# A four-layer graph network kernel: an edge pass whose sort scatter, list words and dense parts move, and wide products between layers

## What was changed

In the edge pass GpSimd issues the sort's scatter behind the last column of the second group and no longer behind its fourth. TensorE reads the words of the first group in the first unit of each half tile, and clears the sums only when it adds the first column. The seven dense masks stand one column later in VectorE's order, the first of them five columns later; six of the seven takings of sums stand one column later, and that of the second unit two columns earlier. The weights of the next layer are fetched by SyncE at its end and not by ScalarE at its start, and ScalarE's load of the table waits for the first list. In the layer turn the residual and the bias of four tiles are added by one product each instead of four; the marks and the bias rows for that are cleared by GpSimd and loaded in nine small transfers.

```diff
@@ edge_pass, SyncE
                     turns(sp, body)
+                    if fetch is not None:
+                        fetch_layer(sp, m, k, *fetch)
@@ edge_pass, GpSimd
-                                if sorting and (q, j) == (1, 3):
+                                if sorting and (q, j) == (1, S - 1):
                                     pool.wait_ge(m["evicted"], i + 1)
@@ edge_pass, TensorE
                         pe.sem_inc(read[q], 1)
-
+                        return loaded
+
+                    def clear_sums(i, q):
                         pe.wait_ge(m["sum_taken"], i * 2 + (q + 1))
                         clear(q)
-                        return loaded
 
                     def add_columns(i, q, loaded, columns):
+                        if columns[0] == 0:
+                            clear_sums(i, q)
...
                                 if u in (0, 4):
                                     count_earlier(i)
+                                    loaded = load_words(i, 0)
                                 if u == 2:
-                                    add_columns(i, 0, load_words(i, 0), range(S))
+                                    add_columns(i, 0, loaded, range(S))
                                 if u == UNITS - 1:
-                                    loaded = load_words(i, 0)
                                     add_columns(i, 0, loaded, range(S // 2))
@@ edge_pass, ScalarE
                     if mode == "attend":
+                        act.wait_ge(listed[0], 48)
                         for h, (t0, t1) in enumerate(((0, 24), (24, T))):
                             act.dma_start(k.x1[:, t0:t1, 0:P], table_d[t0 * P:t1 * P].rearrange("(t p) c -> p t c", p=P)
                                           ).then_inc(m[f"x_loaded{h}"], 16)
-                    if fetch is not None:
-                        fetch_layer(act, m, k, *fetch)
@@ places in VectorE's order: (half, group, column) of each unit
-MASK_AT = ((0, 0, -1), (0, 0, 8), (0, 0, 13), (0, 1, 3), (0, 1, 11), (1, 0, 4), (1, 0, 12))
-TAKE_AT = ((0, 0, 14), (0, 1, 4), (0, 1, 12), (1, 0, 3), (1, 0, 13), (1, 1, 2), (1, 1, 10))
+MASK_AT = ((0, 0, 4), (0, 0, 9), (0, 0, 14), (0, 1, 4), (0, 1, 12), (1, 0, 5), (1, 0, 13))
+TAKE_AT = ((0, 0, 15), (0, 1, 2), (0, 1, 13), (1, 0, 4), (1, 0, 14), (1, 1, 3), (1, 1, 11))
@@ layer_turn, SyncE
-                sp.dma_start(k.marks[0:2], k.marks_d.rearrange("r (t p) -> r t p", p=P)).then_inc(m["marked"], 16)
+                sp.wait_ge(m["unmarked"], 2)
+                of_group = k.marks_d[:, 0:(NGB - 1) * GB * P].rearrange("r (g j p) -> r j g p", j=GB, p=P)
+                for j in range(GB):
+                    sp.dma_start(k.marks[32 * j:32 * j + 2, 0:NGB - 1, :], of_group[:, j]).then_inc(m["marked"], 16)
+                    sp.dma_start(add4[32 * j + 1:32 * j + 2, j, :], I["L0_gnn_bO"][ds(l, 1)]).then_inc(m["marked"], 16)
+                sp.dma_start(k.marks[0:2, NGB - 1, :], k.marks_d[:, (NGB - 1) * GB * P:NPAD]).then_inc(m["marked"], 16)
@@ layer_turn, TensorE
-                        for j, t in enumerate(group_tiles(g)):
-                            o = sum_ps[g % 2][:, j, :]
-                            pe.matmul(o, k.ident[:], k.h[:, t, :], start=True, stop=False)
-                            pe.matmul(o, k.marks[0:2, t, :], k.add2[0:2], start=False, stop=False)
-                            mm = pe.matmul(o, at[g % 2][:, j, :], wvo[:], start=False, stop=True)
+                        n = len(group_tiles(g))
+                        pe.matmul(sum_ps[g % 2][:, 0:n, :], k.ident[:], k.h[:, g * GB:g * GB + n, :], start=True, stop=False,
+                                  skip_group_check=True)
+                        pe.matmul(sum_ps[g % 2][:, 0:n, :], k.marks[0:BROWS, g, :], add4[0:BROWS, 0:n, :], start=False, stop=False,
+                                  skip_group_check=True)
+                        for j in range(n):
+                            mm = pe.matmul(sum_ps[g % 2][:, j, :], at[g % 2][:, j, :], wvo[:], start=False, stop=True, skip_group_check=True)
@@ layer_turn, GpSimd
+                    pool.memset(add4[:], 0.0).then_inc(m["unmarked"], 1)
+                    pool.memset(k.marks[:, 0:NGB, :], 0.0).then_inc(m["unmarked"], 1)
```

More of the change, by code:

```diff
@@ L2690, with fetch_layer @@
 GB = 4
-FETCHED = {False: 10, True: 8}
+FETCHED = {False: 9, True: 7}
 NGB = -(-T // GB)
+BROWS = 32 * (GB - 1) + 2
 def group_tiles(g):
     return range(g * GB, min(g * GB + GB, T))
-def fetch_layer(act, m, k, I, l, last):
+def fetch_layer(sp, m, k, I, l, last):
     def matrix(n, j):
@@ L2706, in column, with layer_turn @@
         return I[f"L0_gnn_{n}"][ds(j, 1)].rearrange("a (p n) -> (a p) n", n=1)
[L2708 to L2711, removed]
+    sp.dma_start(k.raw["WV"][:], matrix("WV", l)).then_inc(m["fetched"], 16)
+    sp.dma_start(k.raw["WO"][:], matrix("WO", l)).then_inc(m["fetched"], 16)
+    sp.dma_start(k.bv[:], column("bV", l), allow_slow_non_contiguous=True).then_inc(m["fetched"], 16)
     for n, o in (("ln_g", k.gb), ("ln_b", k.bb)):
-        act.dma_start(o[:], I[f"L0_gnn_{n}"][ds(l, 1)].rearrange("a n -> (a n)").partition_broadcast(P)).then_inc(m["fetched"], 16)
+        sp.dma_start(o[:], I[f"L0_gnn_{n}"][ds(l, 1)].rearrange("a n -> (a n)").partition_broadcast(P)).then_inc(m["fetched"], 16)
     if last:
-        act.dma_start(k.w1[:], I["L0_gnn_Wout"]).then_inc(m["fetched"], 16)
-        act.dma_start(k.b1[:], row(I["L0_gnn_bout"])).then_inc(m["fetched"], 16)
+        sp.dma_start(k.w1[:], I["L0_gnn_Wout"]).then_inc(m["fetched"], 16)
+        sp.dma_start(k.b1[:], row(I["L0_gnn_bout"])).then_inc(m["fetched"], 16)
         return
[L2718 to L2724, removed]
+    sp.dma_start(k.raw["WQ"][:], matrix("WQ", l + 1)).then_inc(m["fetched"], 16)
+    sp.dma_start(k.raw["WK"][:], matrix("WK", l + 1)).then_inc(m["fetched"], 16)
+    sp.dma_start(k.bq[:], column("bQ", l + 1), allow_slow_non_contiguous=True).then_inc(m["fetched"], 16)
+    sp.dma_start(k.bk[:], column("bK", l + 1), allow_slow_non_contiguous=True).then_inc(m["fetched"], 16)
+def layer_turn(nc, k, I, l, last):
+    x_d = I["x"]
     made = ["WV"] if last else ["WV", "WQ", "WK"]
@@ L2730, in layer_turn @@
                                "summed_ps", "stat", "rooted", "scale", "normed", "stored", "rows_ps", "rows", "out_ps", "out_taken",
-                               "scattered", "marked"] + [f"kept{g}" for g in range(NGB if last else 0)])
+                               "scattered", "marked", "unmarked"] + [f"kept{g}" for g in range(NGB if last else 0)])
         wt = {n: buf(nc, s, f"wt_{n}", [P, P + 1]) for n in made}
         wvo = buf(nc, s, "wvo", [P, P])
+        add4 = buf(nc, s, "lt_add", [P, GB, P])
         wz = buf(nc, s, "wz", [P, P + 1])
@@ L2765, in _ @@
                     pe.transpose(w_ps[:, r, :], k.raw[n][:], k.ident[:])
-                pe.matmul(w_ps[0:1, 3, :], k.bv[:], k.raw["WO"][:], start=True, stop=True).then_inc(m["raw_ps"], 1)
-                pe.wait_ge(m["raw"], 2)
+                pe.matmul(w_ps[0:BROWS, 3, :], k.bv[:].to_broadcast([P, BROWS]), k.raw["WO"][:], start=True, stop=True).then_inc(m["raw_ps"], 1)
+                pe.wait_ge(m["raw"], 1)
                 pe.matmul(made_ps[:, 0, :], wt["WV"][:, 0:P], k.raw["WO"][:], start=True, stop=True).then_inc(m["made_ps"], 1)
@@ L2797, in _ @@
                             pe.wait_ge(m["made"], 1)
-                            pe.wait_ge(m["marked"], 16)
+                            pe.wait_ge(m["marked"], 16 * (2 * GB + 1))
+                            pe.wait_ge(m["raw"], 2)
                         if g >= 2:
                             pe.wait_ge(m["normed"], g - 1)
-                        for j, t in enumerate(group_tiles(g)):
-                            o = sum_ps[g % 2][:, j, :]
-                            pe.matmul(o, k.ident[:], k.h[:, t, :], start=True, stop=False)
-                            pe.matmul(o, k.marks[0:2, t, :], k.add2[0:2], start=False, stop=False)
-                            mm = pe.matmul(o, at[g % 2][:, j, :], wvo[:], start=False, stop=True)
+                        n = len(group_tiles(g))
[5 more added lines that the diff above has]
+                            mm = pe.matmul(sum_ps[g % 2][:, j, :], at[g % 2][:, j, :], wvo[:], start=False, stop=True, skip_group_check=True)
                         mm.then_inc(m["summed_ps"], 1)
@@ L2884, in _ @@
                 dve.tensor_copy(wt["WV"][:, 0:P], w_ps[:, 0, :]).then_inc(m["raw"], 1)
-                dve.tensor_copy(k.add2[0:1], w_ps[0:1, 3, :]).then_inc(m["raw"], 1)
+                for j in range(GB - 1):
+                    if j == 0:
+                        dve.wait_ge(m["unmarked"], 2)
+                    own(dve.tensor_copy(add4[32 * j:32 * j + 1, j, :], w_ps[32 * j:32 * j + 1, 3, :]))
+                own.wait()
+                dve.tensor_copy(add4[BROWS - 2:BROWS - 1, GB - 1, :], w_ps[BROWS - 2:BROWS - 1, 3, :]).then_inc(m["raw"], 1)
                 dve.wait_ge(m["made_ps"], 1)
```

(6 more changed lines are left out.)

## The program it belongs to

```python
def _L0_gnn_ref(x, edge_index, Wn, bn, WQ, bQ, WK, bK, WV, bV, WO, bO, ln_g, ln_b, Wout, bout):
    h = x @ Wn + bn
    for l in range(4):
        Q = h @ WQ[l] + bQ[l]; K = h @ WK[l] + bK[l]; V = h @ WV[l] + bV[l]
        scores = jnp.sum(Q[dst] * K[src], axis=-1) * scale
        e = jnp.exp(scores - segment_max(scores, dst)[dst])
        attn = e / segment_sum(e, dst)[dst]
        messages = segment_sum(attn[:, None] * V[src], dst)
        h = _layernorm(h + messages @ WO[l] + bO[l], ln_g[l], ln_b[l])
    return h @ Wout + bout
```

## The kernel as it stood

| | |
|---|---|
| median of 3 runs | 9752.66 us (9742.35 to 9769.48) |
| the profiled execution | 9746.23 us, span 9744.8 us |
| TensorE busy (products; weight loads) | 5388.1 us, 55%; 4350.3 us, 45% |
| VectorE busy | 4363.8 us, 45% |
| ScalarE busy | 2635.4 us, 27% |
| GpSimd busy | 4662.4 us, 48% |
| the rows' gathers of L0 (line 1973, from the table) | 2432, 951 ns each |
| the sort's scatters (line 1979) | 72, from 859.6 to 5987.3 us |
| mean granted clock of TensorE | 0.721 of full speed |

### Its profile

The page is one execution under the profiler, slowest core; times in us unless marked ns, Lnnn a source line. Parts: engine busy times, 40 slices in busy tenths (PEclk is TensorE's granted clock), DMA queues, the critical chain, the costliest instruction groups (busy, mean ns, idle before and its releaser), DMA issues. The chain is left out here.

```text
span 9744.8 us, 129339 instructions
## 1 busy us (share of the span) xinstructions
PE 5388.1 (55%) x28962; PEld 4350.3 (45%) x28963; DVE 4363.8 (45%) x13513; ACT 2635.4 (27%) x7476; POOL 4662.4 (48%) x4878
## 2 busy tenths in 40 slices
PE   4303555555555565555655555444444454886888
PEld 3202444444444444444544444322222234776787
DVE  7502444424444334444344444344444454444544
ACT  0101222232222232222322222223333333443111
POOL 1574544544444444455445454245555544554554
PEclk8556777767777677777677776666666667888889
DMA  4202222212212121222112221122222213222222
GB/s 158 78 1 56 62 61 59 61 48 61 61 57 62 43 65 58 61 61 62 49 56 62 59 63 48 33 91 74 69 70 73 71 52 95 64 65 58 69 70 61
DMA packets 404677, 615.62 MB, mean 63 GB/s; under 512 B 213467, under 2 KB 255994, under 8 KB 403885
## 3 DMA queue, kind: packets, MB, share of 16 engines
q0 software_dynamic: 169952, 363.29, 12.9%
q1 hardware_dynamic: 211126, 200.20, 7.2%
q10 hardware_dynamic: 23130, 47.29, 1.5%
HBM read 528.32 MB, written 82.09 MB: 63 GB/s over the span
## 5 line engine op out<-in xcount | busy, mean ns | idle before, releaser
L1973 POOL DMA_INDIRECT rows<-table_d,meta x2432 | 2313.1, 951 | 1651.1 <-issue 758.3
L2037 PE MATMUL ps_total<-weighted_rows,ident 128*128 128x129 f32 (+1 forms) x6464 | 1584.3, 407 | 1470.7 <-issue 1033.6
L2037 PEld LDWEIGHTS ps_total<-weighted_rows,ident 128*128 128x128 f32 x6464 | 1269.3, 263 | 1821.3 <-issue 1711.7
L2373 DVE SCALAR_TENSOR_TENSOR prod<-rows,q_rows 128x129 f32<-128x129 f32 x2432 | 695.7, 294 | 1458.0 <-issue 1328.8
L1973 POOL DMA_INDIRECT rows<-pairs_d,meta x800 | 773.3, 967 | 718.2 <-DVE once_weighted L2433 462.0
L2073 PE MATMUL dense_sums<-x_rows,dense_power_t 128*128 128x129 f32 x3528 | 626.6, 331 | 661.3 <-issue 307.8
L2073 PEld LDWEIGHTS dense_sums<-x_rows,dense_power_t 128*128 128x128 f32 x3528 | 559.9, 239 | 707.4 <-issue 558.0
L2159 ACT COPY dense_power_t<-dense_turned 128x512 f32<-128x512 f32 x504 | 265.7, 527 | 2223.0 <-PE dense_turned L2064 819.5
L2141 ACT ACTIVATE weighted_rows<-rows,power 128x129 f32<-128x129 f32 x2432 | 729.6, 390 | 4.9
L2197 ACT ACTIVATE weighted_rows<-once_weighted,of_relation 128x136 f32<-128x136 f32 x1600 | 487.1, 394 | 468.8 <-DVE once_weighted L2433 446.1
L1532 POOL DMA_INDIRECT tile_rows<-table_d,tile_halves x441 | 417.3, 946 | 387.2 <-PE tile_sums L1783 254.8
(11 more groups left out here) (700 smaller groups left out, 9626.6 us busy)
## 6 DMA issues: line engine op xcount, KB each, us to landing
dense_masked<-dense_masks_d SPq DMA_DIRECT2D x252, 448.0 KB
rows<-table_d,meta POOLq DMA_INDIRECT x2432
dense_masks_d<-unmasked ACTq DMA_DIRECT2D x9, 3136.0 KB
src_store<-near_window_d SPq DMA_DIRECT2D x50, 384.0 KB
near_window<-near_window_d SPq DMA_DIRECT2D x48, 384.0 KB
rows<-pairs_d,meta POOLq DMA_INDIRECT x800
tile_rows<-table_d,tile_halves POOLq DMA_INDIRECT x441
tile_rows<-made_d,tile_halves POOLq DMA_INDIRECT x441
```

The costliest lines, as they stand in the source:

```text
L1973: pool.indirect_dma_start(rows[q][:, j, 0:width], None, table_d, bass.IndirectOffsetOnAxis(meta[q][:, j, number:number + 1], 0)).then_inc( ...
L2037: mm = pe.matmul(total[:, q, ds(part, 1), 0:W].rearrange("p a w -> p (a w)"), k.ident[:], wide[:, j % WS, :], start=False, stop=True, skip ...
L2373: own(dve.scalar_tensor_tensor(prod[:, j % 2, :], rows[q][:, j, :], -1.0, query, ALU.mult, ALU.mult, accum_out=score[:, j, :]))
```

## Measured

New time over old: 1.0411, so slower.

The changed kernel takes 10150.58 us (10138.31 to 10169.54) against 9750.26 us, medians of eight runs each, a ratio of 1.0411 (95% interval 1.0396 to 1.0426): 400 us slower, where 760 us faster was forecast. The profiled execution has a span of 10159.4 us.

A forecast was written before the change was run, and what follows sets the result against it. It took the gathering of rows to set the pace: net 10 us a turn by 72, 720 us, plus 40 us at the layers' starts, gave 8990 us, range 8700 to 9380.

The forecast's parts named there:

- The step that failed: In the turns of the four layers, GpSimd's gathering of rows sets the pace; net gain 10 us by 72, 720 us.
- GpSimd's wait for the sort's value: At the scatter in the second group's gathers: putting it behind all sixteen saves 10.5 us a turn.
- 4.5 us given back for TensorE and ScalarE: In each turn VectorE then runs into TensorE's dense chain and ScalarE's weighing, losing about 4.5 us.
- the 1328.8 us of VectorE's waiting before its products: VectorE, before its products: it pays there for GpSimd's waits for scatter and list, 18 us a turn.
- The term for the list: TensorE reads the first group's words earlier, freeing its next list: half of GpSimd's list wait goes, 4 us a turn.
- A layer's start: ScalarE no longer issues the first weight matrix there, but the table load starts later: gain 10 us by 4, 40 us.
- The wide products: In the layer turn, set against the extra clearing and small loads, they were counted as nothing.
- The rival it named: Dense chain sets the turn, early rows buy nothing, masks and clearing add 10 to 15 us a layer: near 9800 us; slower 0.05.

The follow-up runs named there:

- the breaks: The changed kernel with GpSimd waiting ahead of columns 4, 8 and 12 of each group until the two columns before had landed: 9230.38 us, ratio 0.9202.
- run 41: Not a numbered run: a run of gathers, more than 8 us into which 41 to 49% of VectorE's register operations took over 300 ns.

## Looking back

### Why the prediction was wrong

**The main cause.** The move of the sort's scatter behind all sixteen gathers of the second group made the kernel slower, because it took away a pause in GpSimd's gathers. Moved alone it cost 5.5% (ratio 1.0547); with everything else of the change in place and the scatter alone put back, the kernel was 1% faster than before (0.9900). That it is the pause was shown by putting other pauses in: with GpSimd made to wait three times in each group of sixteen until its last gathers had landed, the changed kernel took 0.9202 of the kernel before, and with the same waits at places where they do not pause, 1.0322. Each ratio is to the kernel before on the same chip.

**The step that failed.** The forecast held that the gathering of rows sets the pace. So it took GpSimd's wait for the sort's value (10.5 us a turn) as time that the gathers lose and VectorE pays for, and counted all of it as gained; with half of the wait for lists and 4.5 us given back for TensorE and ScalarE that made a net 10 us a turn, 72 times. Two things in it failed.

First, VectorE did not wait for rows. The forecast read the 1328.8 us of VectorE's waiting before its products as the price of late gathers, but the trace names no releaser for it, and in the kernel before each product started at least 10.4 us after its gather had been issued, with a landing some 2.3 us after the issue begins. Gathers that come sooner had nothing to give.

Second, the forecast put at nothing what gathers without a pause cost the other engines. More than 8 us into an unbroken run VectorE ran 0.94 register operations (the sequencer's address and wait steps between instructions) per us in the kernel before and 0.66 after the change, against 4.7 and 4.3 in a pause. A semaphore of TensorE's for a product that ended at 2584.38 us reached VectorE at 2599.16 us, 3 us after the last gather of the run; for that product 58 of 69 updates were over 3 us late after the change, and none of 72 before it or with the scatter put back. The wait that the forecast wanted to save was time in which the others did their work.

**What came of the terms.** The scatter's wait fell by 470 of its 755.8 us and VectorE's wait before its products by 311 us, but nothing was gained by it: GpSimd's wait for the weighing rose from 280.7 to 980.0 us and for lists from 599.3 to 857.0 us, as weighing and lists hang on engines that were held up. A tile of two turns went from 126.2 to 139.6 us; the forecast had it 20 us shorter. The term for the list, 4 us a turn for reading the words earlier, named a real effect that bought no time: with the early reading undone the wait for lists was 1515.6 us and that for the weighing was gone, and the kernel took 1.0387 of the kernel before, against 1.0411.

**The small terms.** A layer's start was to gain 10 us; the first tile of a layer came 12 us later instead (677.9 against 628.6 us over four). This loss is the scatter's as well: with the scatter put back alone the four starts took 615.0 us, on a chip where the kernel before is 3% slower. The wide products with their clearing and loads were counted as nothing; the way from a layer's last tile to the next gather fell from 979.2 to 895.8 us, 21 us a layer. That part of the change was undervalued, but it could not make up for the tiles' 428 us.

**The rival it named** was half right. Slower was given a chance of 0.05, near 9800 us, for the case that the dense chain and not the gathers sets the turn, so that early rows buy nothing. They did buy nothing, but the dense chain was not the pace: with the breaks the same chain, at the same columns, ran through a tile in 111.6 us. The trace of the kernel before held signs of the cause. Of 1366 us that VectorE stood idle before its products, 678 fell more than 8 us into a run of gathers and 303 in the 3 us behind one, and 49% of its register operations that late in a run took over 300 ns. The forecast never asked when in a run the waits fall, nor whether the rows were there.

### What to carry to other kernels

An engine's wait is not a loss by itself: before it is taken away, look at what the other engines get done during it, and whether they slow down while that engine works. Before a wait is put down to data that come late, look whether the data had landed. Where GpSimd issues many gathers in a row, sort the other engines' waits by how long the run has lasted; if they cluster at its end, break the run by waiting for a landing every few gathers, which cost some 2.4 us a time here and took the changed kernel from 1.0411 to 0.9202 of the kernel before. Move one part of a change at a time when several touch the same loop: here 5% of loss hid a gain of 1%.

### What the runs showed of the hardware

Long runs of indirect gathers, one every 1.25 us, slow the sequencers of engines that have no part in them. In pauses of over 3 us no register operation of VectorE took over 300 ns, before or after the change; more than 8 us into a run 41 to 49% did, at some 700 ns instead of 45. SyncE's slowed as well, ScalarE's did not. TensorE's updates for the sort's count came up to 17.7 us late in the changed kernel, while landings of gathers still came about 2.3 us after their issue. The first 4 us of a run show next to none of it; in the run shown above it ended 3 us after the last gather.

The Trainium skill, in "Trainium Architecture — The Big Picture" (What this means for kernel authors), says that the engines are independent processors and that one's work does not block another's unless a semaphore stands between them. This trace does not agree for gathers: VectorE's own register operations slowed from 45 to 700 ns, four in five of the slow ones with no semaphore. "DMA: Bandwidth & Descriptors" of the Trainium skill (Anatomy of one DMA — SWDGE (gpsimd) path) gives a fixed cost of about 2.0 us for a transfer that GpSimd issues; the gathers here, which land a median of 2.3 us after their issue begins, agree with it.

What gathers and sequencers share was not shown: no run told a limit on descriptors in flight from one on what GpSimd writes while it makes them, and a pause that does not let the gathers land was not tried. Nor was the later place of the dense parts undone alone; the runs only bound it, with the rest of the change beside the scatter, to a gain of 1%.
